# A hybrid conv-attention block on one core: the next image's group norm moved into the tail of the image before it

## The chip, the core and the metric

The kernel runs on one core of a Trainium2 chip. The metric is the device time of one execution in microseconds (us), lower is better. Five engines work from queues of their own and meet only through semaphores: PE (TensorE, matrix multiplications; PEld is its weight load), DVE (VectorE), ACT (ScalarE), POOL (GpSimd) and SP (SyncE, which issues the DMAs). An engine takes its instructions strictly in the order written, so an instruction that waits holds up all that stands behind it.

## The reference

Sixteen images of 192 channels and 32 x 32 points go one by one through the same block:

```
x = x + conv_ssm(group_norm(x, 32 groups))           # 1
t = tokens(x)
t = t + attention(layer_norm(t))                     # 2  six heads, causal
t = t + experts(layer_norm(t))                       # 3  top 2 of 4, hidden 768
conv_ssm(u): z, xBC, dt = u @ in_proj
             xBC = silu(conv3x3(xBC) + b);  dt = softplus(dt + bias)
             y = chunked scan(xBC, dt) in 8 chunks of 128 tokens
             out = (layer_norm(y) * w + b) * z @ out_proj
group_norm(v): (v - mean) / sqrt(var + 1e-5), each group over 6 channels and all points
experts(t):  sum over e of gate[e] * (gelu(t @ w1[e] + b1[e]) @ w2[e] + b2[e])
```

All is computed in float32. Where a product needs full precision and the fast matrix format carries less, both operands are split into a high and a low part and several products are summed.

## The kernel before, in words

One image takes one turn of a loop (`front(it, experts)`, written once for each engine). Part 3 of an image, the experts, is not done in that turn: it is cut into 48 feed-forward **units** (0 to 47, six to each of eight blocks), which are laid between the steps of the next image's turn. A unit `u` is: on PE five multiplications `up` into a bank of `h_ps` (L1122); on ACT two `Gelu` passes over that bank (`gelu`, L919 and L920), the second rounded to the high part; on POOL the low part `h_lo`, raw less high (L839); on PE five multiplications `down` into `y_ps` (L1155 to L1160). On PE `up(u)` stands ahead of `down(u-2)`, and `gelu(u)` waits for `down(u-2)`. After six units PE spreads a row of gate weights (`gate_row`, L1146), ACT copies it (L925), and DVE scales the sums and adds them to `acc` (`add_outputs`, L503 to L515). The last `add_outputs` of a half image tells SP to store it.

The turn around the change, in the order of time:

- **The tail** of image `it`: attention's output (`t2`, L779), its layer norm (statistics L552 and L555, root on ACT L934, scaling L783), the transposes and splits that make `ffn_in` (`split3`: PE L1182, high parts ACT L941, low parts DVE L564 and L568), the last units 44 to 47, `add_outputs(7)`, the gate scores (PE L1130 to L1132), the choice of two experts on DVE (L794 to L817, ending in `gates`), and the transposed sum that starts `acc` (PE L1182, ACT L930, which waits until the old `acc` is stored).
- **The head** of image `it + 1`: group norm. DVE takes statistics of `x_raw` (L575, L578), PE averages them over the groups twice (mean, then variance, L1204), ACT takes the root (L947), DVE scales `x_raw` (L594), ACT rounds the high parts of `x_hat` (L951, L952), DVE takes the low parts (L601, L603). Between these lie units 0 to 5 of image `it`'s experts; `gates_across` transposes `gates` (L1165) and `spread_gates` on DVE lays them out (L522 to L527).
- **The convolution stage**: seven projections of `x_hat` on PE (`proj` 0 to 6, ten L1122 each), of which 0 to 3 go through ACT into the padded `x_pad` (two slots) and 4 to 6 into `z_t`. DVE convolves 0 to 3, nine taps each (L643, then eight L645); ACT applies `Silu` (L975). A small chain for `dt` (Exp L995, Ln L1000) runs beside. Units 6 to 11 stand on PE behind `proj` 2. The scan starts when the last `Silu` is done.

Nothing schedules this at run time; the order is that of the code, and waits are on constants counted per image. PSUM banks are handed round in a list fixed beforehand (`psum_plan`): a fill of a bank waits until the fill before it was read.

## Time and profile before

| | |
|---|---|
| median of 3 runs | 6834.5 us (6831.05 to 6834.95) |
| profiled execution, its own time | 6831.1 us |
| span of its trace | 6829.3 us |
| busy PE, DVE, ACT, POOL | 5837.1, 4090.8, 3583.9, 1494.9 us |
| mean granted TensorE clock | 0.935 of full speed |
| instructions | 106089 |

The span runs from the first to the last instruction. Busy times overlap, so they don't add up; a time is gained only where an engine waits for something that ends last.

### The profile page before, as it was taken

Reading aid. Unit: us, or ns where it says so; the run is one execution under the profiler, and the core shown is the slowest. Engines: PE = TensorE matmul, PEld = TensorE weight load, DVE = VectorE, ACT = ScalarE, POOL = GpSimd, SP = SyncE. Lnnn points to the kernel's source line nnn. Section 1 sums busy time; section 2 is a strip of 40 time slices with the busy share of each in tenths; the row PEclk is TensorE's granted clock in tenths of the full one; section 3 lists DMA queues with packets and bytes.
Section 4 is the critical chain, followed back from the end, with each engine's and each line's share of the span. In section 5 each row is a group of like instructions: output and inputs, shape, how many; then the busy total and the mean of one; then the engine's idle time right before and its main releaser. Section 6 shows DMA issues by size and latency. Waiting matters only on the chain.

```text
span 6829.3 us, 106089 instructions
## 1 busy us (share of the span) xinstructions
PE 5837.1 (85%) x33712; PEld 4064.5 (60%) x33712; DVE 4090.8 (60%) x8329; ACT 3583.9 (52%) x6241; POOL 1494.9 (22%) x1252
## 2 busy tenths in 40 slices
PE   4788979889898888978889798897988889888898
PEld 3456556565656666566665666655656565666656
DVE  6556575565665647566565755657556566665752
ACT  2335555555555554545555555555555555555554
POOL 1002121221312212122131311212122121221214
PEclk9779999999998998989999999999989999899999
DMA  1000000000000000000000000000000000000000
GB/s 54 5 8 8 7 10 3 11 8 11 6 3 11 8 11 6 3 11 8 11 6 10 5 8 11 8 7 10 3 11 8 11 6 3 11 8 11 6 3 8
DMA packets 24088, 61.35 MB, mean 9 GB/s; under 512 B 5074, under 2 KB 5972, under 8 KB 23508
## 3 DMA queue, kind: packets, MB, share of 16 engines
q1 hardware_dynamic: 23508, 54.02, 2.6%
...
## 4 chain that ended last, share of the span: by engine, by line
PE 57%; DVE 24%; issue 10%; ACT 6%; DMA 1%; DVEq 1%; SPq 0%; POOL 0%; ACTq 0%; POOLq 0%
PE h_ps L1122 10%; DVE xs L645 9%; PE front_ps L1386 6%; PE front_ps L1122 5%; PE front_ps L1182 4%; PE front_ps L1370 4%; PE h_ps L1357 3%; PE front_ps L1399 3%; PE front_ps L1261 2%; PE front_ps L1316 2%; PE front_ps L1264 2%; PE y_ps L1155 2%; PE y_ps L1159 2%; PE y_ps L1160 2%; PE y_ps L1156 1%
## 5 line engine op out<-in xcount | busy, mean ns | idle before, releaser
L839 POOL TENSOR_TENSOR h_lo<-h_raw,h_hi 128x512 fp32r<-128x512 f32 x768 | 1004.8, 1313 | 4277.6 <-ACT h_hi L920 4277.6
L1122 PE MATMUL h_ps<-ffn_in,w 128*128 128x512 f32 x3840 | 1106.4, 423 | 126.9 <-issue 48.6
L919 ACT ACTIVATE h_raw<-h_ps,b 128x512 f32<-128x512 f32 x768 | 528.9, 689 | 784.2 <-PE y_ps L1160 426.2
L1122 PEld LDWEIGHTS h_ps<-ffn_in,w 128*128 128x128 f32 x3840 | 744.6, 202 | 328.7 <-ACT h_hi L920 64.6
L930 ACT ACTIVATE probs<-front_ps 128x512 f32<-128x512 f32 (+3 forms) x1152 | 506.7, 489 | 558.0 <-PE front_ps L1373 371.8
L740 DVE TENSOR_REDUCE mx<-h_ps 128x1 f32<-128x512 f32 (+1 forms) x960 | 493.2, 553 | 411.2 <-PE h_ps L1357 258.5
L645 DVE SCALAR_TENSOR_TENSOR xs<-x_pad,conv_w,xs 128x1024 f32<-128x1024 f32 (+1 forms) x512 | 650.6, 1271 | 18.3
L920 ACT ACTIVATE h_hi<-h_ps,b 128x512 fp32r<-128x512 f32 x768 | 525.0, 684 | 0.0
L1386 PE MATMUL front_ps<-probs,ones 128*32 128x512 f32 (+3 forms) x2304 | 503.0, 515 | 0.0
L1386 PE MATMUL front_ps<-probs,v_tok 128*32 128x512 f32 (+3 forms) x2304 | 503.0, 515 | 0.0
L1370 PEld LDWEIGHTS front_ps<-q_t,k_t 98*128 98x128 f32 x1152 | 217.7, 197 | 415.2 <-ACT probs L930 252.9
L1370 PE MATMUL front_ps<-q_t,k_t 98*128 98x512 f32 (+3 forms) x1152 | 434.3, 431 | 21.3 <-ACT probs L930 21.3
L1122 PE MATMUL front_ps<-x_hat,w_in 128*128 128x512 f32 x1120 | 321.9, 445 | 104.0 <-ACT x_pad L966 77.9
L1357 PE MATMUL h_ps<-k_t,q_t 96*128 96x512 f32 (+1 forms) x960 | 333.6, 411 | 43.1 <-DVE k_t L733 27.8
L919 ACT ACT_TABLE_LOAD x181 | 232.2, 1283 | 246.7 <-PE h_ps L1122 183.0
L1182 PE MATMUL front_ps<-ident,xs 128*128 128x128 f32 x768 | 139.7, 309 | 249.9 <-ACT xs L975 131.5
L1122 PEld LDWEIGHTS front_ps<-x_hat,w_in 128*128 128x128 f32 x1120 | 239.7, 218 | 172.3 <-ACT x_pad L966 85.0
L1159 PE MATMUL y_ps<-h_lo,w 128*128 128x512 f32 x768 | 315.3, 411 | 27.4 <-POOL h_lo L839 27.4
L1155 PE MATMUL y_ps<-h_hi,w 128*128 128x512 f32 x768 | 315.4, 411 | 8.9 <-DVE acc L511 8.9
L503 DVE SCALAR_TENSOR_TENSOR y_ps<-y_ps,b,gate_rows 128x512 f32<-128x512 f32 x256 | 181.3, 754 | 218.1 <-PE y_ps L1160 215.6
L1156 PE MATMUL y_ps<-h_hi,w 128*128 128x512 f32 x768 | 307.0, 400 | 0.0
L1157 PE MATMUL y_ps<-h_hi,w 128*128 128x512 f32 x768 | 305.8, 398 | 0.0
...
## 6 DMA issues: line engine op xcount, KB each, us to landing
...
```

Of the source, the lines that this page charges most:

```text
L645: last = v.scalar_tensor_tensor(conv_sum, win, w, conv_sum, ALU.mult, ALU.add)
L740: v.reduce_max(mx[:, k:k + 1], bank(("max", h, k))[:, 0:n], AXX).then_inc(S["drained_dve"], 1)
L839: p.tensor_tensor(h_lo[:, u % 2, :], h_raw[:, u % 2, :], h_hi[:, u % 2, :].bitcast(F32), ALU.subtract).then_inc(S["h_lo_ready"], 1)
L919: s.activation(h_raw[:, u % 2, :], up_ps(u), ACT.Gelu, bias=b1[:, col:col + 1])
L920: s.activation(h_hi[:, u % 2, :], up_ps(u), ACT.Gelu, bias=b1[:, col:col + 1]).then_inc(S["h_hi_ready"], 1)
L930: s.activation(dst, src, func, **kw).then_inc(S["drained_act"], 1)
L1122: last = mm(dst, l, r, start=start and i == 0, stop=stop and i == 4)
L1155: mm(y, w[:, 0:P], h_hi[:, h, :], start=ht == 0, stop=False)
L1159: mm(y, w[:, 0:P], h_lo[:, h, :], start=False, stop=ht == HT - 1)
L1357: last = mm(ps[:, 0:n], q_t[0:3 * AD, h % 2, tok(t)], k_t[0:3 * AD, h % 2, c0:c0 + n], start=True, stop=not diagonal)
L1370: last = mm(ps[:, 0:n], k_t[0:3 * AD + 2, h % 2, tok(t)], q_t[0:3 * AD + 2, h % 2, c0:c0 + n], start=True, stop=not diagonal)
L1386: last = mm(o[r:r + AD, :], w, probs[:, k % 4, 0:n], start=k < 3, stop=k in (4, 10, 11), skip_group_check=True)
```

## The change

The group norm of image `it + 1` is taken out of its own turn and laid between the steps of image `it`'s tail (the first image's is done ahead of the loop, by `first_norm` and the like). Units 0 to 5 move from the head into the convolution stage, behind projections 0 and 1; units 6 to 11 then follow behind projections 2 and 3. `group_mean`, the matrix of the averages, gets a place of its own and is loaded right behind the image. Because the last image has no next one, its turn is taken out of the loop and written once more without the added steps (`more` is false there).

```diff
+            def load_means():
+                sp.dma_start(group_mean[:], ins["group_mean"].rearrange("p (s m) -> p s m", s=2)).then_inc(S["gm_in"], 16)
...
                 load_image(it + 1)
+                load_means()
...
-            def load_means(it):
-                sp.wait_ge(S["drained_act"], read(it, ("t2t", HALVES - 1, 1)))
-                sp.dma_start(x1[:, 5:8, :].rearrange("p a b -> p (a b)")[:, 0:4 * P], ins["group_mean"]).then_inc(S["gm_in"], 16)
...
+            def gn_sums(nx, s, n):
+                if (s, n) == (0, 0):
+                    dve.wait_ge(S["x_in"], at(nx, "x_in", PER["x_in"]))
+                return v.bn_stats(gn_st[:, s, n, :], x_raw[:, s, half(n)])
+            def gn_means(nx):
+                for s in range(2):
+                    last = v.bn_aggr(gn_mv[:, s, :], gn_st[:, s].rearrange("p a b -> p (a b)"))
+                last.then_inc(S["gn_stats"], 1)
+            def gn_squares(nx, link):
+                dve.wait_ge(S["gn_filled"], at(nx, "gn_filled", 1))
+                dve.wait_ge(S["gn_stats"], at(nx, "gn_stats", 1))
+                v.tensor_copy(gn_t[:, 1, :], gn_ps["mean"])
+                v.tensor_tensor(gn_t[:, 0, :], gn_mv[:, :, 0], gn_ps["mean"], ALU.subtract).then_inc(S["gn_read"], 1)
+                dve.wait_ge(S["gn_read"], at(nx, "gn_read", 1))
+                link(v.tensor_tensor(gn_t[:, 2, :], gn_t[:, 0, :], gn_t[:, 0, :], ALU.mult))
+                v.tensor_tensor(gn_t[:, 2, :], gn_t[:, 2, :], gn_mv[:, :, 1], ALU.add).then_inc(S["gn_sq"], 1)
+            def gn_variance(nx):
+                dve.wait_ge(S["gn_filled"], at(nx, "gn_filled", 2))
+                v.tensor_scalar(gn_t[:, 3, :], gn_ps["var"], 1e-5, None, ALU.add).then_inc(S["gn_read"], 1)
+            def gn_apply(nx, link):
+                dve.wait_ge(S["gn_root"], at(nx, "gn_root", 1))
+                link(v.reciprocal(gn_t[:, 5, :], gn_t[:, 4, :]))
+                link(v.scalar_tensor_tensor(gn_t[:, 0, :], gn_t[:, 1, :], -1.0, gn_t[:, 5, :], ALU.mult, ALU.mult))
+                for s in range(2):
+                    last = v.tensor_scalar(x_raw[:, s, :], x_raw[:, s, :], gn_t[:, 5, s:s + 1], gn_t[:, 0, s:s + 1],
+                                           ALU.mult, ALU.add)
+                last.then_inc(S["xn_ready"], 1)
+            def gn_low(nx):
+                dve.wait_ge(S["xn_ready"], at(nx, "xn_ready", 1))
+                dve.wait_ge(S["xhi_ready"], at(nx, "xhi_ready", 1))
+                v.tensor_tensor(x_hat[:, C_LO, :], x_raw[:, 0, :], x_hat[:, A_HI, :].bitcast(F32), ALU.subtract)
+                low = x_hat[REST:P, B_MIX, :]
+                v.tensor_tensor(low, x_raw[REST:P, 1, :], low.bitcast(F32), ALU.subtract).then_inc(S["xhat_ready"], 1)
...
+                    if k == 2 and more:
+                        gn_variance(it + 1)
                     dve.wait_ge(S["ln_root"], at(it, "ln_root", k + 1))
...
-                    spread_gates(it)
-                dve.wait_ge(S["xn_ready"], at(it, "xn_ready", 1))
...
+                if experts:
+                    spread_gates(it)
                 dve.wait_ge(S["pad_zero"], at(it, "pad_zero", 1))
...
-                    if experts and m == 0:
-                        add_outputs(it, 0)
                     if m > 0:
                         time_steps(m)
+                    if experts and m == 1:
+                        add_outputs(it, 0)
...
+                    if more and 2 <= c < 6:
+                        last = gn_sums(it + 1, (c - 2) // 2, c % 2)
+                if more:
+                    link(last, apart=True)
+                    gn_means(it + 1)
                 row_stats(t2, "t2")
+                if more:
+                    gn_squares(it + 1, link)
                 rstd(ln_mv[:, :, 1], ln_mv[:, :, 0], 2)
                 for c in range(CH):
                     v.tensor_scalar(t2n[:, c, :], t2[:, c, :], ln_t[:, 1, c:c + 1], ln_t[:, 2, c:c + 1],
                                     ALU.mult, ALU.add).then_inc(S["t2n_ready"], 1)
+                if more:
+                    gn_apply(it + 1, link)
                 split_low("split3", ffn_in)
+                if more:
+                    gn_low(it + 1)
                 if experts:
                     add_outputs(it, 7)
...
+                with dve.Fori(1, images - 1) as it:
+                    front(it, True, True)
             if images > 1:
-                with dve.Fori(1, images) as it:
-                    front(it, True)
+                front(images - 1, True, False)
...
-                if experts:
-                    low_halves(it, range(0, 4))
...
-                    low_halves(it, range(4, 2 * HT))
+                    low_halves(it, range(0, 2 * HT))
...
+            def gn_root(nx):
+                act.wait_ge(S["gn_read"], at(nx, "gn_read", 2))
+                s.activation(gn_t[:, 4, :], gn_t[:, 3, :], ACT.Sqrt).then_inc(S["gn_root"], 1)
+            def gn_high(nx):
+                act.wait_ge(S["xn_ready"], at(nx, "xn_ready", 1))
+                s.activation(x_hat[:, A_HI, :], x_raw[:, 0, :], ACT.Copy)
+                s.activation(x_hat[:, B_MIX, :], x_raw[:, 1, :], ACT.Copy).then_inc(S["xhi_ready"], 1)
...
-                if experts:
-                    for u in range(3):
-                        gelu(it, u)
...
+                first, second = (range(k * HT, (k + 1) * HT if experts else k * HT) for k in range(2))
                 act.wait_ge(S["pad_zero"], at(it, "pad_zero", 1))
                 projected(0)
+                for u in first[:3]:
+                    gelu(it, u)
                 projected(1)
-                units = range(HT, 2 * HT if experts else HT)
-                for u in units[:3]:
+                for u in first[3:]:
                     gelu(it, u)
+                if experts:
+                    gate_row(it, 0)
                 act.wait_ge(S["conv_done"], at(it, "conv_done", 1))
                 projected(2)
-                for u in units[3:]:
+                for u in second[:3]:
+                    gelu(it, u)
+                act.wait_ge(S["conv_done"], at(it, "conv_done", 2))
+                projected(3)
+                act.wait_ge(S["dt_neg"], at(it, "dt_neg", 1))
+                s.activation(dt_tmp[:, 1], dt_tmp[:, 0], ACT.Exp).then_inc(S["dt_exp"], 1)
+                for u in second[3:]:
                     gelu(it, u)
                 if experts:
                     gate_row(it, 1)
                 silu(0)
-                act.wait_ge(S["dt_neg"], at(it, "dt_neg", 1))
-                s.activation(dt_tmp[:, 1], dt_tmp[:, 0], ACT.Exp).then_inc(S["dt_exp"], 1)
                 silu(1)
-                for m in range(3, CONV_TILES + G):
+                for m in range(4, CONV_TILES + G):
                     projected(m)
...
-                gelus(42, 43, 44, 45)
+                gelus(42, 43, 44)
                 root(2)
-                gelus(46, 47)
+                if more:
+                    gn_root(it + 1)
+                gelus(45, 46, 47)
                 if experts:
                     gate_row(it, 7)
                 split_high("split3", ffn_in)
+                if more:
+                    gn_high(it + 1)
...
+            def gn_average(nx, which, event, src):
+                pe.wait_ge(S[event], at(nx, event, 1))
+                for m in range(2):
+                    for s in range(2):
+                        last = mm(gn_ps[which][:, m:m + 1], group_mean[:, s, m * P:(m + 1) * P], src(s), start=s == 0, stop=s == 1)
+                last.then_inc(S["gn_filled"], 1)
+            def gn_mean(nx):
+                pe.wait_ge(S["gm_in"], at(nx, "gm_in", 16))
+                gn_average(nx, "mean", "gn_stats", lambda s: gn_mv[:, s, 0:1])
+            def gn_var(nx):
+                gn_average(nx, "var", "gn_sq", lambda s: gn_t[:, 2, s:s + 1])
...
-                if experts:
-                    gates_across(it)
-                    for u in range(3, HT):
-                        unit(it, u)
...
+                        if experts and (m, n) == (1, 0):
+                            pe.wait_ge(S["gt_step"], prev(it, "gt_step", 2))
                         pe.wait_ge(reader(before(("proj", m, n))), freed(it, ("proj", m, n)))
...
-                    if m == 0 and experts:
-                        finish(it, 0)
...
-                    if m == 2 and experts:
-                        for u in range(HT, 2 * HT):
+                    if experts:
+                        if m == 0:
+                            gates_across(it)
+                        if m == 2:
+                            finish(it, 0)
+                        if m == 4:
+                            finish(it, 1)
+                        for u in range(3 * m, 3 * m + 3 if m < 4 else 0):
                             unit(it, u)
-                        finish(it, 1)
...
                 piece(ups=[44], downs=[42])
+                if more:
+                    pe.wait_ge(reader(("t2", CH - 1)), read(it, ("t2", CH - 1)))
+                    gn_mean(it + 1)
                 piece(ups=[45], downs=[43])
+                if more:
+                    gn_var(it + 1)
                 piece(ups=[46], downs=[44])
                 piece(ups=[47], downs=[45], row=7)
...
+                if more:
+                    pe.wait_ge(S["gn_read"], at(it + 1, "gn_read", 2))
```

Three places show how the instructions move. First DVE's tail; before, between the scaling of the layer norm (`v_tok`) and the last `add_outputs` (`y_ps`):

```order
L783 TENSOR_SCALAR v_tok<-x,ln_t 128x192 x8
...
L564 TENSOR_TENSOR ffn_in<-front_ps,ffn_in 128x512
...
L568 TENSOR_TENSOR ffn_in<-front_ps,ffn_in 64x512
...
L503 SCALAR_TENSOR_TENSOR y_ps<-y_ps,b,gate_rows 128x512 x2
```

The same place now:

```order
L824 TENSOR_SCALAR v_tok<-x,ln_t 128x192 x8
L559 RECIPROCAL gn_t<-gn_t 128x2
...
L562 TENSOR_SCALAR x_raw<-x_raw,gn_t 128x1024 x2
...
L631 TENSOR_TENSOR ffn_in<-front_ps,ffn_in 128x512
...
L635 TENSOR_TENSOR ffn_in<-front_ps,ffn_in 64x512
L570 TENSOR_TENSOR x_hat<-x_raw,x_hat 128x1024
L572 TENSOR_TENSOR x_hat<-x_raw,x_hat 64x1024
...
L502 SCALAR_TENSOR_TENSOR y_ps<-y_ps,b,gate_rows 128x512 x2
```

The scaling of the next image stands ahead of `ffn_in`'s low parts, and the low parts of `x_hat` stand behind them, ahead of `add_outputs(7)` and all of the gate's steps.

Second PE at the turn of the loop; before (`gn_mv` and `gn_t` are the group norm's averages, `gates` the transposed choice, the rows into `h_ps` and `y_ps` units):

```order
L1122 MATMUL h_ps<-ffn_in,w 128x512 x5
L1155 MATMUL y_ps<-h_hi,w 128x512
...
L1204 MATMUL front_ps<-gn_mv,x 128x1 x4
...
L1204 MATMUL front_ps<-gn_t,x 128x1 x4
...
L1165 MATMUL front_ps<-ident,gates 32x128
```

The same place now:

```order
L1180 MATMUL front_ps<-x_hat,w_in 128x512 x5
...
L1180 MATMUL front_ps<-x_hat,w_in 128x512 x5
...
L1238 MATMUL front_ps<-ident,gates 32x128
...
L1180 MATMUL h_ps<-ffn_in,w 128x512 x5
```

The turn now begins with projection 0, and the first unit stands behind it.

Third ACT in the convolution stage, around the projection that fills the third and fourth part of `x_pad`; before:

```order
L925 ACTIVATE gate_rows<-h_ps 128x512
L975 ACT_TABLE_LOAD
L975 ACTIVATE xs<-xs,conv_b 128x1024
L995 ACT_TABLE_LOAD
L995 ACTIVATE x<-x 128x96
...
L975 ACT_TABLE_LOAD
L975 ACTIVATE xs<-xs,conv_b 128x1024
...
L962 ACTIVATE x_pad<-front_ps 64x16x32
```

And now:

```order
L1008 ACTIVATE x_pad<-front_ps 64x16x32
L1010 ACTIVATE x_pad<-x_pad 64x33
L1012 ACTIVATE x_pad<-front_ps 64x32
L1040 ACT_TABLE_LOAD
L1040 ACTIVATE x<-x 128x96
...
L966 ACT_TABLE_LOAD
L966 ACTIVATE h_raw<-h_ps,b 128x512
L967 ACTIVATE h_hi<-h_ps,b 128x512
```

The fourth fill of `x_pad` and `dt`'s Exp now stand ahead of three units, and the first two `Silu` passes (`xs`) behind them.

## Rows read from the trace of the kernel before

**Rows 1.** page: the busy line, then the chain that ended last, by engine.

```profile
PE 5837.1 (85%) x33712; PEld 4064.5 (60%) x33712; DVE 4090.8 (60%) x8329; ACT 3583.9 (52%) x6241; POOL 1494.9 (22%) x1252
...
PE 57%; DVE 24%; issue 10%; ACT 6%; DMA 1%; DVEq 1%; SPq 0%; POOL 0%; ACTq 0%; POOLq 0%
```

**Rows 2.** instructions on `x_raw` and `x_hat`: count, ns min/median/max, first and last start.

```profile
L594 DVE TENSOR_SCALAR x_raw<-x_raw,gn_t x32: 804/811/816, 71.2 to 6295.9; 128x1024 f32<-128x1024 f32 x32
...
L951 ACT ACTIVATE x_hat<-x_raw x16: 1056/1060/1062, 72.8 to 6300.8; 128x1024 fp32r<-128x1024 f32 x16
...
L603 DVE TENSOR_TENSOR x_hat<-x_raw,x_hat x16: 1222/1222/1223, 76.1 to 6304.2; 64x1024 fp32r<-64x1024 f32 x16
```

**Rows 3.** DVE at one boundary: start us, duration us, line, count [idle before <-releaser].

```profile
5864.57 0.19 DVE L817 TENSOR_TENSOR gates<-gt,ln_t 128x32 f32<-128x32 f32 x1
5868.09 2.47 DVE L575 BATCH_NORM_STATS2 gn_st<-x_raw 128x6 f32<-128x512 f32 x4 [3.33 <-issue]
...
5880.23 0.27 DVE L522 CAST gates_t<-front_ps 32x128 fp32r<-32x128 f32 x1
...
5881.08 0.68 DVE L527 TENSOR_TENSOR gates_t<-gates_s,chunk_pick 64x512 fp32r<-64x512 f32 x1
...
5892.32 0.76 DVE L643 TENSOR_SCALAR xs<-x_pad,conv_w 128x1024 f32<-128x1024 f32 x1 [3.38 <-ACT x_pad L930]
```

**Rows 4.** PE at the same boundary, columns as in Rows 3.

```profile
5859.16 2.31 PE L1182 MATMUL front_ps<-ident,x 128*128 128x128 f32 x16
5864.98 4.08 PE L1122 MATMUL h_ps<-ffn_in,w 128*128 128x512 f32 x10 [3.52 <-issue]
...
5875.03 0.98 PE L1204 MATMUL front_ps<-gn_mv,x 128*128 128x1 f32 x8
```

**Rows 5.** stretches: busy us (count) by engine, PEclk granted, DMA share, GB/s.

```profile
5865.00:5868.00 3.00, 3.00 (x7) 2.42 (x8) 0.00 (x0) 1.91 (x4) 0.00 (x0) 0.50 0.06 16
...
5903.00:5922.00 19.00, 18.18 (x76) 13.56 (x74) 18.71 (x14) 12.69 (x18) 8.14 (x6) 1.00 0.01 1
...
5927.00:5931.00 4.00, 3.88 (x9) 3.11 (x10) 3.89 (x4) 2.05 (x6) 0.00 (x0) 0.50 0.00 0
```

**Rows 6.** DVE in the tail, columns as in Rows 3.

```profile
5847.53 0.20 DVE L545 RECIPROCAL ln_t<-ln_t 128x8 f32<-128x8 f32 x1 [4.01 <-ACT ln_t L934]
...
5852.31 0.69 DVE L564 TENSOR_TENSOR ffn_in<-front_ps,ffn_in 128x512 fp32r<-128x512 f32 x1 [1.93 <-ACT ffn_in L941]
...
5855.18 0.69 DVE L568 TENSOR_TENSOR ffn_in<-front_ps,ffn_in 64x512 fp32r<-64x512 f32 x1
5856.85 1.42 DVE L503 SCALAR_TENSOR_TENSOR y_ps<-y_ps,b,gate_rows 128x512 f32<-128x512 f32 x2 [0.98 <-PE y_ps L1160]
```

**Rows 7.** ACT in the tail, columns as in Rows 3.

```profile
5846.00 1.28 ACT L934 ACT_TABLE_LOAD   x1
...
5851.59 1.24 ACT L941 ACTIVATE ffn_in<-front_ps 128x512 fp32r<-128x512 f32 x2
...
5864.66 0.60 ACT L930 ACTIVATE acc<-front_ps 128x512 f32<-128x512 f32 x1 [3.20 <-DMA out_dram<-acc]
```

**Rows 8.** PE, a unit in the tail, columns as in Rows 3.

```profile
5846.72 1.30 PE L1122 MATMUL h_ps<-ffn_in,w 128*128 128x512 f32 x5
5847.85 0.39 PE L1155 MATMUL y_ps<-h_hi,w 128*128 128x512 f32 x1
```

**Rows 9.** DVE in the convolution stage, columns as in Rows 3.

```profile
5893.11 10.53 DVE L645 SCALAR_TENSOR_TENSOR xs<-x_pad,conv_w,xs 128x1024 f32<-128x1024 f32 x8
...
5907.37 15.24 DVE L645 SCALAR_TENSOR_TENSOR xs<-x_pad,conv_w,xs 128x1024 f32<-128x1024 f32 x8
...
5936.19 6.26 DVE L645 SCALAR_TENSOR_TENSOR xs<-x_pad,conv_w,xs 128x512 f32<-128x512 f32 x8
```

**Rows 10.** POOL during the second convolution, columns as in Rows 3.

```profile
5909.49 1.29 POOL L839 TENSOR_TENSOR h_lo<-h_raw,h_hi 128x512 fp32r<-128x512 f32 x1 [1.00 <-ACT h_hi L920]
```

**Rows 11.** ACT at the convolution stage's end, columns as in Rows 3.

```profile
5942.49 0.72 ACT L975 ACTIVATE xs<-xs,conv_b 128x512 f32<-128x512 f32 x1 [1.90 <-DVE xs L645]
```

122 lines of the change are left out of this document (47 added, 75 removed).

## The prediction

> **What bounds the kernel now.** I read the page's busy line first, then its chain, then one boundary between two images on DVE, PE and ACT. PE is busy 85% of the span and DVE 60%, yet the chain that ended last is 57% PE, 24% DVE and 10% "issue" [rows 1]: no engine sets the time alone, so a stretch is worth what ends last in it. Group norm occurs 16 times, its last step starting at 76.1 us for the first image and 6304.2 us for the last, so a turn takes (6304.2 - 76.1) / 15 = 415.2 us [rows 2].
>
> At a boundary the reader should follow DVE [rows 3]. It ends `gates` at 5864.76, sits 3.33 us at the turn of the loop, and starts the first convolution at 5892.32: 27.6 us in which it does little. PE takes part in the same pause (3.52 us behind the last transposes), and then runs its first ten unit multiplications in 4.08 us [rows 4], since the granted clock is the lower level, 1.2 GHz (0.50), in that stretch [rows 5]. The head is a chain of small steps through four engines with six units stuck between them. In the convolution stage DVE is the bound: the first convolution's eight long taps take 10.53 us, the second's 15.24 us [rows 9], and the stage ends with the last `Silu` at 5943.21 [rows 11], 50.9 us after its start.
>
> **What the change removes.** The 27.6 us from `gates` to the first convolution. Nothing in it is deleted except one pair of table loads on ACT; all else must find a place in the tail or the convolution stage. I walk that one boundary with the durations of the rows, on the trace's own times.
>
> **The tail.** The four statistics of `x_raw` (2.47 us for four, [rows 3]) stand between the `t2` additions, where DVE waits for PE; I cost them at nothing, and at 2.5 us if that cover were gone. The two aggregates and the four small steps between PE's averages cost DVE about 0.9 us (estimate from steps of 0.19, [rows 3]). `root(2)` comes one unit earlier, so layer norm's own root is not late. But the second average stands on PE behind the downs of unit 43 and takes 0.98 us [rows 4], so DVE has it at about 5846.5, ACT has both roots at 5846.9, and unit 45's Gelu, which was done at 5846.0 [rows 7], comes only behind them and another table load of 1.28 us: done at 5849.5. The ups of unit 47 wait for it and start at 5849.55 instead of 5846.72 [rows 8]. The pause of about 1 us that followed on PE goes, and the splits of `ffn_in` start on ACT at 5853.8 instead of 5851.59 [rows 7]. DVE ends them at 5858.0 instead of 5855.87 [rows 6]: 2.1 us late. The two scalings of `x_raw` (0.81 us each, [rows 2]) lie in DVE's wait of 1.93 us for these splits [rows 6], at nothing.
>
> Then the low parts of `x_hat`. ACT makes the high parts behind its last split (two of 1.06 us) and ends 1.2 us after DVE is free; DVE then takes two of 1.23 [rows 2]. So `add_outputs(7)` starts 2.1 + 1.2 + 2.45 us later, less the 0.98 us that it waited for PE before [rows 6], with 0.1 for semaphores: 4.9 us later, at 5861.75. The gate's steps behind it, the store and the new sum shift with it. Tail: **+4.9 us**; `gates` end at 5869.65.
>
> **The new start.** ACT may overwrite `acc` once the store has landed: 5864.66 before [rows 7], now 5869.55. Projection 0 needs the first bank of that sum, read 1.2 us later: 5870.8. PE's loop pause of 3.52 us and DVE's of 3.33 us now lie under this wait. PE has idled, so I price projection 0 at the lower clock, 4.2 us for ten by the 4.08 of [rows 4]. `gates_across` adds 0.3 and `spread_gates` 1.5 (0.27 + 0.21 + 0.28 + 0.68, first and last in [rows 3]). The first convolution starts at 5876.95, **7.3 us** after `gates`, in place of 27.6. With the full clock it would be 2.1 us less. SP issues the matrix of the averages earlier, right behind the image, while attention's output is still being finished, so it costs nothing; if it came late, PE would stand at the first average.
>
> **The convolution stage.** It gains six units on PE, ACT and POOL. The cost on DVE is the collision that the rows show: the second convolution ran beside five low parts of 1.29 us on POOL [rows 10] and its taps took 15.24 instead of 10.53, 0.94 us lost for each. I charge 0.94 for each of three low parts beside convolution 0, three beside 1 and four beside 2 (the other two fall beside `add_outputs(0)`). Bounds: 0 and 1.29 each.
>
> [...]
>
> From the first convolution: 11.3 + 3 x 0.94 = 14.1 us, twice, `dt`'s first steps 1.0, `add_outputs(0)` 2.6 (two of 0.7 and two of 0.65): 31.9 us. All the units before it end earlier on PE. Behind it PE holds seventeen groups of five multiplications (the downs of unit 6, projection 3, units 9 to 11, projections 4 to 6, two last downs) at 1.13 us from one group to the next [rows 8], the gate row 0.5 and about 1.3 of pauses for banks: 21.0 us. ACT then ends with an eviction, two table loads of 1.28 [rows 7], Ln, and two `Silu` (0.72 for the half-size one [rows 11], about 1.15 for the other): 5.4 us. DVE meanwhile needs 15.1 + 0.9 + 6.75 + 0.75 = 23.5 us for convolutions 2 and 3 (6.26 us of long taps in [rows 9]) and the last `Silu`: 2.9 us less than PE and ACT, so here they end last. Stage: 31.9 + 26.4 = 58.3 us instead of 50.9: **+7.4 us**.
>
> **The sum.** -27.6 + 4.9 + 7.3 + 7.4 = -8.0 us for a boundary. There are 15. The one behind the first image has no units in its tail; its head is shorter and its tail less disturbed, and I take the same price. The last turn, now outside the loop, has the same steps. 15 x 8.0 = 120 us. The profiled execution took 6831.1 us (span 6829.3 and 1.8 around it), 3.4 us under the median of 6834.5, so 6711 on its own scale and **6714 us** on the median's.
>
> **Rivals.** (1) *More is lost on DVE.* If convolutions 0 and 1 run at the contended speed throughout, as convolution 1 does now (16.5 us), `add_outputs(0)` comes 4.8 us later and with it all behind: gain 3.2 a boundary, 48 in all: 6786 us. For it: POOL and ACT work beside every tap. Against: three low parts of 1.29 us cannot cover 14 us of taps. [...] (2) *More is saved.* If the clock is full at the start (2.1), and the Gelu behind the root is not what the splits wait for (2.1), gain about 12: 6654 us. For it: PE's first stretch is one long stream now. Against: it follows a pause, and 1.2 GHz follows a pause in both stretches of [rows 5] that it is granted in. (3) *Slower: the lower clock stays through the convolution stage.* PE's work there (38 groups of five and the `dt` projection, some 45 us at full clock) would double. It decides from the point where the added multiplication time on the path passes 8 us, that is if 7 of the seventeen groups behind `add_outputs(0)` run at 1.2 GHz; the whole chain there, 19 us more, gives 11 a boundary, 6999 us. For it: the stretch at 5927 us, after an idle one, is granted 0.50. Against: with PE fed by units the clock is 1.00 for 19 us [rows 5], and the new order feeds it more evenly. (4) *Nothing is gained, because the waits come back.* The averages stand in PE's queue ahead of units 45 and 46, and the low parts of `x_hat` ahead of the gate; if each round trip costs 4 us more than walked, 8 are gone: 6834 us. For it: every one of them crosses two engines. Against: the same trips in the head were walked with the same rows.
>
> **How the numbers follow.** Forecast 0.52 (its own range 6690 to 6745), rival 1 0.17, rival 2 0.15, rival 3 0.07, rival 4 0.09 (half within, some on either side). A difference below 0.2% (14 us) counts as none. Faster: 0.52 + 0.17 + 0.15 + 0.02 = 0.86; same 0.05; slower 0.09. The range 6650 to 6790 holds the forecast, rivals 1 and 2 and leaves rivals 3 and 4 out.
>
> **What would show it.** `gates` to the first convolution about 7 us, with PE's first projection waiting for ACT's sum (L986) and not for `x_hat`; DVE's `add_outputs(7)` about 21 us after the last `t2` addition instead of 16.4; unit 45's Gelu behind both roots; long taps of convolutions 0, 1 and 2 at 13 to 15 us each; the last `Silu` waiting for ACT's own loads and not for DVE. The forecast is wrong if the convolution stage takes more than 66 us, or if the tail grows by more than 9.

## The result and the profile after

The changed kernel took 6778.1 us (median of 6 runs, 6772.7 to 6783.3), the kernel before 6832.8 in the same sessions: ratio 0.9923, interval 0.9909 to 0.9937. It is 55 us (0.8%) faster; the forecast was 120 us faster. The profiled execution's span is 6779.4 us, 49.9 less than that of before.

The page of the changed kernel, the busy line and the chain that ended last, answers [rows 1]:

```profile
PE 5820.8 (86%) x33712; PEld 4047.9 (60%) x33712; DVE 4220.7 (62%) x8329; ACT 3544.6 (52%) x6210; POOL 1577.8 (23%) x1252
...
PE 61%; DVE 21%; issue 9%; ACT 7%; DMA 1%; DVEq 1%; POOL 0%; SPq 0%; ACTq 0%; POOLq 0%
```

PE does the same work. DVE and POOL have become busier (130 and 83 us) with the same number of instructions: the same instructions take longer, for DVE's taps and POOL's low parts because they now lie beside each other more often (below).

An image's turn falls into four parts, read from the instructions on DVE and ACT: from the first convolution's start to the last `Silu` (the stage), from there to the last `t2` addition (the middle), to the end of `gates` (the tail), and to the next first convolution (the head). Means over the fourteen boundaries between images with a full turn before them, in us:

| | stage | middle | tail | head | period |
|---|---|---|---|---|---|
| before | 50.0 | 313.6 | 24.7 | 28.1 | 416.4 |
| forecast, against the boundary it walked | 50.9 -> 58.3 | as before | +4.9 | 27.6 -> 7.3 | -8.0 |
| after | 62.7 | 313.4 | 29.6 | 7.3 | 413.0 |

So a boundary gives 3.4 us and not 8.0: 14 x 3.4 = 48. The first image's turn is 12.2 shorter, its start 1.8 later and the last turn, from its first convolution to the end, 8.3 longer (its stage +10.8, its tail +2.1, its middle -4.6): 48 + 12.2 - 1.8 - 8.3 = 50 us.

The head and the tail came out as the forecast had them. Timeline of the changed kernel at the boundary behind image 7 (start us, duration us, engine, line, count, idle before and its releaser), the answer to [rows 3, 4]:

```profile
3352.76 0.19 DVE L862 TENSOR_TENSOR gates<-gt,ln_t 128x32 f32<-128x32 f32 x1
3352.81 0.60 ACT L986 ACTIVATE acc<-front_ps 128x512 f32<-128x512 f32 x1 [3.15 <-DMA out_dram<-acc]
...
3354.04 4.60 PE L1180 MATMUL front_ps<-x_hat,w_in 128*128 128x512 f32 x10 [3.92 <-ACT acc L986]
...
3358.78 0.28 DVE L521 CAST gates_t<-front_ps 32x128 fp32r<-32x128 f32 x1 [5.83 <-PE front_ps L1238]
...
3360.24 0.74 DVE L677 TENSOR_SCALAR xs<-x_pad,conv_w 128x1024 f32<-128x1024 f32 x1
```

PE's first projection waits for ACT's new sum, and that for the store; nothing waits for `x_hat`. From the end of `gates` at 3352.95 to the first convolution it is 7.3 us where [rows 3] had 27.6.

The convolution stage behind it did not. DVE, POOL, PE and the stage's end on ACT in the same turn, each with the idle time before it, against [rows 9 to 11]:

```profile
3361.02 13.25 DVE L679 SCALAR_TENSOR_TENSOR xs<-x_pad,conv_w,xs 128x1024 f32<-128x1024 f32 x8
...
3374.97 15.05 DVE L679 SCALAR_TENSOR_TENSOR xs<-x_pad,conv_w,xs 128x1024 f32<-128x1024 f32 x8
...
3392.29 1.28 DVE L510 TENSOR_TENSOR acc<-y_ps,acc 128x512 f32<-128x512 f32 x2
...
3394.27 11.43 DVE L679 SCALAR_TENSOR_TENSOR xs<-x_pad,conv_w,xs 128x1024 f32<-128x1024 f32 x8
...
3420.04 0.26 DVE L659 TENSOR_TENSOR dt_t<-dt_t,x 128x96 f32<-128x96 f32 x1 [3.71 <-ACT x L1050]
```

```profile
3374.29 1.79 POOL L887 TENSOR_TENSOR h_lo<-h_raw,h_hi 128x512 fp32r<-128x512 f32 x1 [5.07 <-ACT h_hi L967]
3376.56 1.75 POOL L887 TENSOR_TENSOR h_lo<-h_raw,h_hi 128x512 fp32r<-128x512 f32 x1 [0.47 <-ACT h_hi L967]
3378.82 1.72 POOL L887 TENSOR_TENSOR h_lo<-h_raw,h_hi 128x512 fp32r<-128x512 f32 x1 [0.51 <-ACT h_hi L967]
3385.26 3.68 POOL L887 TENSOR_TENSOR h_lo<-h_raw,h_hi 128x512 fp32r<-128x512 f32 x2 [4.72 <-ACT h_hi L967]
```

```profile
3385.24 1.42 PE L1180 MATMUL h_ps<-ffn_in,w 128*128 128x512 f32 x5 [0.36 <-ACT h_hi L967]
3393.72 0.76 PE L1213 MATMUL y_ps<-h_hi,w 128*128 128x512 f32 x1 [7.06 <-DVE acc L510]
...
3395.98 4.07 PE L1180 MATMUL front_ps<-x_hat,w_in 128*128 128x512 f32 x10
```

```profile
3419.73 0.28 ACT L1050 ACTIVATE x<-x 128x96 f32<-128x96 f32 x1
...
3421.32 1.76 ACT L1021 ACTIVATE xs<-xs,conv_b 128x1024 f32<-128x1024 f32 x2
```

Five low parts lie beside the second convolution (units 3 to 7), not three: PE and ACT had run ahead of the walk. The second convolution's long taps take 15.05 us, 4.52 over the 10.53 of an undisturbed convolution, 0.90 for each part. Then PE has done all that it may do before `add_outputs(0)` and stands 7.06 us, and the ten multiplications of projection 3 take 4.07 us where a run of ten at the full clock takes 2.43 to 2.6. The stretches around it (busy us and count by engine, granted clock, DMA share, GB/s):

```profile
3384.00:3388.00 4.00, 2.30 (x9) 1.24 (x7) 3.89 (x4) 2.34 (x4) 2.74 (x2) 1.00 0.00 0
3388.00:3392.00 4.00, 0.00 (x0) 0.00 (x0) 3.90 (x7) 0.00 (x0) 0.94 (x1) 0.65 0.00 0
3392.00:3396.00 4.00, 2.28 (x6) 1.83 (x7) 3.93 (x6) 0.00 (x0) 0.00 (x0) 0.50 0.00 0
3396.00:3400.00 4.00, 4.00 (x12) 3.13 (x11) 3.93 (x3) 2.06 (x4) 1.71 (x1) 0.57 0.00 0
```

PE idles, the granted clock falls from 1.00 to 0.50 (2.4 to 1.2 GHz), and the first fifteen multiplications behind the wait pay for it. From the end of `add_outputs(0)` at 3393.57 to the last `Silu`'s end at 3423.08 it is 29.5 us; the forecast had 26.4. The first half of the stage ends at 33.3 instead of 31.9 us.

### The profile page after: what moved, and what is told of

The parts are those of the page before. It is cut to its first block, busy times and chain, and to the rows that moved or that the text cites. A ratio compares the mean times of both kernels' runs of the same rounds, so it can differ in the third digit from the quotient of the medians.

```text
span 6779.4 us, 105059 instructions
## 1 busy us (share of the span) xinstructions
PE 5820.8 (86%) x33712; PEld 4047.9 (60%) x33712; DVE 4220.7 (62%) x8329; ACT 3544.6 (52%) x6210; POOL 1577.8 (23%) x1252
## 4 chain that ended last, share of the span: by engine, by line
PE 61%; DVE 21%; issue 9%; ACT 7%; DMA 1%; DVEq 1%; POOL 0%; SPq 0%; ACTq 0%; POOLq 0%
PE h_ps L1180 10%; PE front_ps L1180 8%; PE front_ps L1445 6%; DVE xs L679 6%; PE front_ps L1255 4%; PE front_ps L1429 4%; PE h_ps L1416 3%; PE front_ps L1458 3%; PE front_ps L1320 2%; PE front_ps L1375 2%; PE front_ps L1323 2%; PE y_ps L1213 2%; PE y_ps L1217 2%; PE y_ps L1218 2%; PE y_ps L1214 2%
## 5 line engine op out<-in xcount | busy, mean ns | idle before, releaser
L887 POOL TENSOR_TENSOR h_lo<-h_raw,h_hi 128x512 fp32r<-128x512 f32 x768 | 1086.2, 1419 | 4056.1 <-ACT h_hi L967 4056.0
L1180 PE MATMUL h_ps<-ffn_in,w 128*128 128x512 f32 x3840 | 1068.1, 412 | 87.7 <-ACT h_hi L967 51.2
L1180 PEld LDWEIGHTS h_ps<-ffn_in,w 128*128 128x128 f32 x3840 | 714.3, 195 | 283.3 <-ACT h_hi L967 79.7
L986 ACT ACTIVATE probs<-front_ps 128x512 f32<-128x512 f32 (+3 forms) x1152 | 506.4, 489 | 562.1 <-PE front_ps L1432 371.3
L774 DVE TENSOR_REDUCE mx<-h_ps 128x1 f32<-128x512 f32 (+1 forms) x960 | 494.0, 553 | 412.8 <-PE h_ps L1416 258.7
L679 DVE SCALAR_TENSOR_TENSOR xs<-x_pad,conv_w,xs 128x1024 f32<-128x1024 f32 (+1 forms) x512 | 725.9, 1418 | 18.2
L1180 PE MATMUL front_ps<-x_hat,w_in 128*128 128x512 f32 x1120 | 336.9, 458 | 77.6 <-ACT acc L986 56.9
```

Source lines behind the costliest of these rows:

```text
L679: last = v.scalar_tensor_tensor(conv_sum, win, w, conv_sum, ALU.mult, ALU.add)
L774: v.reduce_max(mx[:, k:k + 1], bank(("max", h, k))[:, 0:n], AXX).then_inc(S["drained_dve"], 1)
L887: p.tensor_tensor(h_lo[:, u % 2, :], h_raw[:, u % 2, :], h_hi[:, u % 2, :].bitcast(F32), ALU.subtract).then_inc(S["h_lo_ready"], 1)
L986: s.activation(dst, src, func, **kw).then_inc(S["drained_act"], 1)
L1180: last = mm(dst, l, r, start=start and i == 0, stop=stop and i == 4)
```

## The experiments

All times are medians; each stands beside the kernel before, which the session's own median for it keeps at 6832 to 6839 us. The theory at first (A): the missing 4.5 us a boundary are the two low parts more and PE's wait with its low clock. Its rival (B, C): DVE, or the units' own chain, sets the stage's length anyway. Behind the first four runs stands a second question: does the clock of TensorE (PE) behind the stage take back what the stage saves (D), or is a shorter stage simply a shorter turn (E)?

**e1: the sums inside the second convolution.**

```
+ if experts and (m, t) == (1, 5):   # inside the taps' loop
+     add_outputs(it, 0)
- if experts and m == 1:             # behind the time step
-     add_outputs(it, 0)
```

> Only add_outputs(0) is moved: it stands inside the second convolution's nine taps, behind the sixth, not behind all nine and the first time step. Theory A (TensorE stands 7.06 us for the sums of add_outputs(0), and then runs the next multiplications at the lower clock): that wait falls under 1 us, the window behind it shows no granted clock of 0.50, the units' chain ends some 7 us earlier and VectorE's third and fourth convolution end the stage instead; stage 62.8 -> 57 to 58, that is 5 us x 15 = 75, about 6703 us (6690 to 6720). Theory B (the loss is VectorE's own, from GpSimd's lower parts beside the taps, and VectorE sets the stage's end anyway): the wait moves but the last Silu ends within 1 us of where it did, 6762 to 6780 us.

6726.9 us (ratio 0.9849, 0.9829 to 0.9870), 51 less than the changed kernel. The same wait in the turn of image 4, and DVE's last time step:

```profile
1728.81 0.47 PE L1213 MATMUL y_ps<-h_hi,w 128*128 128x512 f32 x1 [0.59 <-DVE acc L510]
```

```profile
1756.62 0.25 DVE L659 TENSOR_TENSOR dt_t<-dt_t,x 128x96 f32<-128x96 f32 x1
```

The wait is 0.59 us, DVE no longer waits for ACT's `Ln`, and the stage is 57.5 us, inside theory A's 57 to 58. The taps of the second convolution still lose to the low parts (9.30 and 5.43 us, 14.73 together), so it is PE's wait that the move takes away. But such a stage is worth 5.2 x 15 = 78 us and 51 came, less than the 58 to 88 that were forecast, because the middle grew: in the execution that was traced, to 315.1 us in eight of the thirteen turns from image 2 on and to 321.8 in five. That execution took 6751.3 us and the other three 6723 to 6729, so the median has probably fewer of the long middles.

**e2: PE kept busy in its wait.**

```
+ for _ in range(6 if u == 8 and nx is not images else 0):
+     five(up_ps(u), ...)          # the same five products, over and over
  five(up_ps(u), ...).then_inc(S["h_filled"], 1)
```

> The order is that of the changed kernel; only the five multiplications of unit 8's first projection are done seven times over, not once, so that TensorE has 6.8 us of work where it stood 7.06 us for add_outputs(0). Theory A: the multiplications behind the wait take 0.40 us each from the first on, not 0.63; from the end of add_outputs(0) to the last Silu 29.5 -> 26.7 us, so 2.8 x 15 = 42 less: about 6736 us (6728 to 6750). Theory B (the clock behind the wait costs nothing, since VectorE's taps set the end): 6770 to 6785 us.

6771.3 us (0.9917, 0.9895 to 0.9939): not to be told from the changed kernel. Yet the part that was tried behaved as in A. PE in the turn of image 8:

```profile
3376.23 8.25 PE L1180 MATMUL h_ps<-ffn_in,w 128*128 128x512 f32 x35 [0.36 <-ACT h_hi L967]
3384.75 0.47 PE L1215 MATMUL y_ps<-h_hi,w 128*128 128x512 f32 x1 [0.28 <-DVE acc L510]
...
3385.99 2.48 PE L1180 MATMUL front_ps<-x_hat,w_in 128*128 128x512 f32 x10
```

Projection 3 takes 2.48 us instead of 4.07 and the stage 60.3 instead of 62.8. The middle grew from 313.3 to 315.9 us, and the period stayed at 412.9. Of the whole, the forecast by A (6728 to 6750) fell.

**e3: two low parts taken away.**

```
- p.tensor_tensor(h_lo[:, u % 2, :], h_raw[:, u % 2, :], ...)
+ w = 8 if u in (6, 7) and nx is not images else 512
+ p.tensor_tensor(h_lo[:, u % 2, 0:w], h_raw[:, u % 2, 0:w], ...)
```

> The lower parts of units 6 and 7, those two that ran beside the last taps of the second convolution though the forecast had them behind it, are made for 8 of their 512 columns; the other columns of those two units keep what stood there, so that part of the computation is left out. Theory A: the eighth and ninth tap go from 2.2 to 1.3 us, add_outputs(0) ends 1.8 us earlier, and all behind it moves with it: 1.8 x 15 = 27, about 6751 us (6742 to 6762). Theory C (the units' chain on TensorE and ScalarE has a length of its own and would end at the same time): 6772 to 6784 us.

6778.4 us (0.9929, 0.9908 to 0.9951): as the changed kernel, which is theory C's number. But the stage shortened by 2.0 us as A said (all nine taps of the second convolution 14.04 us instead of 15.84, PE's wait 5.25 instead of 7.06); the middle grew by 2.5 on average.

**e4: `gn_low` behind `add_outputs(7)`.**

```
- if more: gn_low(it + 1)
  if experts: add_outputs(it, 7)
+ if more: gn_low(it + 1)
```

> Only gn_low of the next image is moved on VectorE: behind add_outputs(7), not ahead of it. If the forecast's reading of the tail holds (gn_low's 2.45 us and the 1.2 us for which it waits stand in the path to the store of the image before, to the start of acc and so to the next image's first projection): add_outputs(7) starts at the end of unit 47's second projection, some 2.7 us earlier, and the first convolution with it: 2.7 x 15 = 40, about 6738 us (6728 to 6752). If the path goes by the gates instead (gn_low only changes its place in it): 1.2 x 15 = 18 at most, 6758 to 6780 us.

6775.1 us (0.9925, 0.9904 to 0.9946). The forecast for this run fell: tail and head together are 1.3 us shorter, not 2.7. ACT and PE at the boundary behind image 8:

```profile
3753.07 0.23 ACT L1154 ACTIVATE gt<-gt 128x32 f32<-128x32 f32 x1 [5.50 <-DVE gt L843]
```

```profile
3756.86 4.63 PE L1180 MATMUL front_ps<-x_hat,w_in 128*128 128x512 f32 x10 [3.10 <-issue]
```

`gn_low` now held up the gates' subtraction; ACT's Exp stands in ACT's queue ahead of the new sum, the last transpositions wait for the same DVE steps, and PE's turn of the loop (3.10 us, no releaser) ended last. And even these 1.3 us, with 1.0 more in the stage, came back as 2.1 in the middle: period 412.8.

So four edits shortened the stage or the tail, and the middle, which none of them touches, took all of it back in e2 to e4 and a part of it in e1. That is where theory D comes from: the granted clock in the middle changes with the time at which the stage ends. Stretches of 30 and 32 us from the last `Silu` on (0 to 30 and 60 to 92 us behind it): first the changed kernel, then e2, then two turns of e1, that of image 4 (middle 315.1) and that of image 3 (321.9).

```profile
3423.00:3453.00 30.00, 26.23 (x199) 19.53 (x200) 17.33 (x44) 11.88 (x27) 14.83 (x14) 0.82 0.00 1
...
3483.00:3515.00 32.00, 23.63 (x148) 18.26 (x147) 20.05 (x48) 21.36 (x37) 6.53 (x5) 1.00 0.10 25
```

```profile
3411.00:3441.00 30.00, 25.83 (x199) 19.12 (x200) 17.78 (x44) 12.27 (x27) 14.81 (x14) 0.83 0.00 1
...
3471.00:3503.00 32.00, 24.25 (x127) 18.10 (x126) 19.59 (x46) 20.18 (x34) 5.25 (x4) 0.84 0.09 25
```

```profile
1759.00:1789.00 30.00, 25.96 (x201) 19.17 (x202) 18.32 (x47) 12.49 (x28) 14.84 (x14) 0.85 0.01 1
...
1819.00:1851.00 32.00, 24.07 (x135) 18.16 (x134) 19.37 (x46) 20.84 (x36) 6.08 (x5) 0.89 0.09 25
```

```profile
1343.00:1373.00 30.00, 27.25 (x154) 20.70 (x155) 14.20 (x38) 11.26 (x26) 13.68 (x13) 0.62 0.00 1
...
1403.00:1435.00 32.00, 25.66 (x150) 18.43 (x149) 19.50 (x50) 16.92 (x31) 4.57 (x4) 0.79 0.08 25
```

The code is the same in all four. In the changed kernel the second stretch is granted 1.00, in e2 0.84, in e1's two turns 0.89 and 0.79, and e1's long turns have 0.62 in the first. Time at the lower clock is twice (1 - clock) times the stretch. Worked out so, with the clock to two places as the profile prints it, for the whole middle of images 2 to 14 in both kernels and in e1 to e3 and e6 to e11 (143 turns), it runs from 16.5 to 49.4 us, and the middle follows it at 306.0 us + 0.315 for each of them, with a correlation of 0.986, and e4, e5 and e12, which the line was not drawn from, lie within 0.8 us of it: the changed kernel 23.1 us and 313.3, e2 33.3 and 315.9, e1 29.0 and 315.1 or 49.4 and 321.8. Even image 0, whose middle is the same code in every kernel with the change, took 301.4 us in e3 (129 us at the lower clock), 313.6 in the changed kernel (160) and 316.4 in e6 (160). This is a correlation so far; the runs that feed PE (e7, e8, e13 to e15) are the test of it.

**e5: e2 and e3 together.** The diffs are those two.

> The edits of e2 and e3 together: TensorE has work while it waits for add_outputs(0), and the lower parts of units 6 and 7 are made for 8 of 512 columns (the rest of those two is left out). The stage comes out at the length that the forecast had: some 58.3 us. Theory E (a shorter stage is a shorter image; e2 and e3 alone gave their 2.6 and 2.1 us back by chance): 4.5 x 15 = 68 less than the changed kernel, about 6711 us. Theory D (a few us saved in the stage are taken again behind it, where TensorE's granted clock falls to its lower level for a stretch whose length hangs on when the stage ends; an image's period stands at one of a few values, 409.6, 413.0 or 416.3 us): periods of 413.0 or 409.6, so 6778 or about 6727, and none of 408.5.

6740.7 us (0.9864, 0.9845 to 0.9882), 37 less than the changed kernel: above D's 6727, far from E's 6711. The stage came out at 59.7 us in all turns but two, for a fault of the experiment: 6.8 us of work were put into a wait that e3's edit had made shorter.

```profile
3370.80 1.28 DVE L510 TENSOR_TENSOR acc<-y_ps,acc 128x512 f32<-128x512 f32 x2
```

```profile
3373.62 0.39 PE L1216 MATMUL y_ps<-h_hi,w 128*128 128x512 f32 x1
```

PE starts 1.5 us behind the sums' end where it starts 0.15 behind it in the changed kernel; without that the stage would have the forecast's 58.3 (an estimate). The periods are 409.6 to 409.8 or 412.5 to 412.9 but for two.

**e6: 2.6 us added ahead of the first convolution.**

```
+ for c in range(4 if experts and m == 0 else 0):
+     v.bn_stats(ln_st[:, c, :], ffn_in[:, A_HI, half(c % 2)].bitcast(F32))
```

> Ahead of the first convolution VectorE does four statistics of 512 columns more, whose results nobody reads: 4 x 0.65 = 2.6 us a boundary on the path that ends the stage. Theory E: 2.6 x 15 = 39 more than the changed kernel, 6817 us, each image's period 415.6. Theory D: each period at 413.0 or 416.3, with the stage 2.6 longer and the stretch from its last Silu to the second sums shorter (413.0) or longer (416.3): 6778 or 6828 us, or between them where images differ, but no period near 415.6.

6827.1 us (0.9988, 0.9978 to 0.9998; 10 runs). The additive 6817 is missed by 10; the periods are 416.2 to 416.6 in twelve of the fourteen turns, not 415.6, as theory D has it with 6828 us (the traced execution, at 6842 us, is the longest of the ten). Head +2.4, stage -0.6, middle +2.1 (29.0 us at the lower clock).

**e7 and e8: PE kept busy ahead of the scan,** in the changed kernel and in e1.

```
+ pe.wait_ge(reader(before(("xt", 0))), freed(it, ("xt", 0)))
+ for _ in range(5):
+     five(bank(("xt", 0)), lambda w: w_1[:, w, 0:P], lambda a: ffn_in[:, a, half(0)], True)
  pe.wait_ge(S["silu_done"], at(it, "silu_done", CONV_TILES))
```

> The changed kernel, with twenty-five multiplications more on TensorE where it stands some 5.4 us between the last projection and the first transposition of the scan (into the bank that the transposition then fills; nobody reads them). Theory D: the granted clock no longer stands at 0.50 in the 11 us behind the last Silu, or for a shorter stretch; the scan's first chunk is 2 to 4 us shorter; 30 to 60 us less than 6778 if nothing behind takes it again, 6770 to 6780 if it does. Theory E (the clock there costs nothing, the other engines set the scan's pace): 6774 to 6784 us, with the first chunk as long as it was.

> e1's order (add_outputs(0) inside the second convolution) and the multiplications of e7 ahead of the scan. Theory D: the six images of e1 whose period was 416.3 (lower clock for 22 us behind the last Silu, where the others had 9) no longer stand out; all images at 409.6 or below: 6690 us or less (6670 to 6700). Theory E: as e1, 6720 to 6730 us.

e7: 6770.1 us (0.9907, 0.9891 to 0.9924): the first stretch had 6.6 us at the lower clock instead of 10.2, the later ones 3 us more. e8: 6688.2 us (0.9786, 0.9770 to 0.9803), 39 less than e1: the middle has 16.5 us at the lower clock and takes 311.7, and the period is 406.2 in all turns but those of images 1 and 14. No turn from image 2 to 14 has the 22 us at the lower clock right behind the `Silu` that e1's long turns have; that of image 1 still has 44 us in all and a middle of 320.5.

**e9, e11 and e12: the tail again.** e11 is the changed kernel and e9 is e8, each with `gn_low` behind the gates' subtraction; e12 is e9 with unit 45's Gelu ahead of both roots.

```
  v.tensor_tensor(lgt, lgt, col...., ALU.subtract).then_inc(S["gate_in"], 1)
+ if more: gn_low(it + 1)
  dve.wait_ge(S["gate_exp"], at(it, "gate_exp", 1))
```

```
- gelus(42, 43, 44)          - gelus(45, 46, 47)
+ gelus(42, 43, 44, 45)      + gelus(46, 47)
```

> The changed kernel with e9's move alone: gn_low behind the gates' subtraction. If the forecast's terms for the tail hold (1.2 us wait for gn_high and 2.45 us gn_low on the path): the first convolution 2.4 to 3.6 us earlier at each boundary, 36 to 54 less, 6724 to 6742 us; by theory D periods of 409.6 and so about 6727, or 413.0 still, where the gain is taken again behind the stage: 6770 to 6780 us.

> e8 with gn_low moved behind the gates' subtraction, into VectorE's wait for ScalarE's Exp, so that add_outputs(7) and the gates' first steps no longer stand behind it. In e4, where gn_low stood between the two, the path went by the gates' Exp, the last transpositions (they wait for the gates' first reading of PSUM) and TensorE's turn of the loop (3.1 us from the last transposition to the first projection). With both out of its way: acc 3 us earlier, the first projection and the first convolution 2.4 to 3.6 us earlier. Theory D: periods 402.8 where e8 had 406.2, 3.4 x 15 = 51 less than 6688: 6637 us (6630 to 6650). If TensorE's turn of the loop or gn_low itself (now 2.4 us behind the gates' start, ahead of the first projection) takes the place: 6675 to 6690 us.

> e9 with unit 45's Gelu ahead of the two roots on ScalarE, where it stood before the change. The forecast counted 2.1 us for its late place (the splits of the tail wait for unit 47's gate row). The roots come some 1.4 us later, units 46 and 47 some 2 us earlier: 1 to 2 us a boundary, 15 to 30 us less than e9, or nothing where the clock takes it again behind; not slower than e9 by more than 10 us.

e11: 6738.6 us (0.9863, 0.9844 to 0.9883): tail and head 2.9 us shorter, the forecast's terms for `gn_high` and `gn_low` hold, and nine of the fourteen periods are at 409.4 to 409.8. e9: 6674.9 us (0.9768, 0.9752 to 0.9785), 13 less than e8 instead of 51: its tail and head are 3.0 shorter too, but the stretch 60 to 92 us behind the `Silu` now has 3.2 to 10.2 us at the lower clock where e8 had none from image 2 on, and the period stayed at 406.1. In six of the fourteen turns it is the stage that gave most of it back, at 59.9 us instead of 57.6. The stretch in image 8, e8 and then e9:

```profile
3430.71:3462.71 32.00, 24.40 (x153) 19.33 (x154) 18.80 (x44) 20.12 (x34) 6.53 (x5) 1.00 0.09 25
```

```profile
3424.40:3456.40 32.00, 25.07 (x132) 19.43 (x133) 18.10 (x42) 19.73 (x32) 5.95 (x5) 0.84 0.09 25
```

e12: 6693.0 us (0.9798, 0.9782 to 0.9815), 18 slower than e9: the expectation fell. The roots wait for unit 45, and the scalings of `x_raw`, which took 3.40 us for two beside POOL's low parts, then stand on DVE ahead of the splits. PE waits for the first of these (2.65 us, in e9 1.74) and then works at the lower clock, 1.2 GHz, until past the last units; DVE, PE and a stretch of the same tail:

```profile
4109.03 3.40 DVE L562 TENSOR_SCALAR x_raw<-x_raw,gn_t 128x1024 f32<-128x1024 f32 x2
```

```profile
4113.09 1.97 PE L1255 MATMUL front_ps<-ident,v_tok 128*128 128x128 f32 x8 [2.65 <-DVE ffn_in L631]
```

```profile
4114.00:4118.00 4.00, 4.00 (x13) 3.32 (x13) 1.39 (x2) 3.48 (x5) 0.00 (x0) 0.50 0.00 0
```

The tail is 2.7 us longer.

**e10: the kernel before with PE kept busy ahead of the scan.** The edit of e7, seven times over.

> The kernel before, with thirty-five multiplications more on TensorE in its 8.6 us between the last projection and the scan's first transposition (as e7 does it for the changed kernel). It shows whether what e8 gained is to be had without the change. Theory D: the granted clock stands at 1.00 behind the last Silu, where it is 0.50 for 12 us; the time falls by one step of 3.4 us an image (6783) or by next to nothing, as in e7 (6825): 6780 to 6830 us. Theory E: 6834 us.

6891.0 us (1.0086, 1.0054 to 1.0119): slower, which neither theory expected. The stretches 0 to 30 and 60 to 92 us behind the `Silu` of image 8, whose middle takes 320.7 us, and the first stretch of image 7 (312.6):

```profile
3463.00:3493.00 30.00, 26.50 (x166) 19.96 (x166) 17.50 (x45) 12.09 (x27) 14.67 (x14) 0.72 0.00 1
...
3523.00:3555.00 32.00, 25.26 (x144) 18.18 (x140) 18.49 (x48) 17.50 (x31) 4.12 (x3) 0.79 0.08 25
```

```profile
3048.00:3078.00 30.00, 24.92 (x215) 18.21 (x213) 22.33 (x55) 14.17 (x33) 16.93 (x16) 1.00 0.00 1
```

With the same filling one turn has the full clock for all of the scan's first chunks, and the next falls to 0.50 some 4 us behind the `Silu`, where PE waits for other engines several times for 0.6 to 1.2 us, and stays there for 17 us. Filling one gap moves the fall, it does not remove it.

**e13 to e15: the gaps behind the scan filled too,** in e9, in the changed kernel and in the kernel before (the last two with the filling of e7 and e10).

```
+ for _ in range(8 if experts and c == CH else 0):      # ahead of the scan's last products
+     mm(front_ps[:, 1, :], w_1[:, 0, 0:P], ffn_in[:, 0, half(0)], start=True, stop=True)
+ for _ in range(9 if experts and c == 2 else 0):       # ahead of the third transposition of y
+     mm(y_ps[:, 1, :], w_1[:, 0, 0:P], ffn_in[:, 0, half(0)], start=True, stop=True)
+ if g == 2: piece(ups=[15 + n])                        # between the transpositions
+ for _ in range(1 if u in (14, 15, 16) and nx is not images else 0): five(up_ps(u), ...)
```

> e9 with TensorE's gaps 59 to 87 us behind the last Silu filled: eight multiplications ahead of the scan's last products, nine ahead of the third transposition of y (their results are written over, nobody reads them), one repetition of the first projections of units 14, 15 and 16, and those of 15 and 16 moved into the gaps between the transpositions. Over eleven runs and 143 images the stretch from the last Silu to the last of the second sums was 306.0 us + 0.315 x the us that TensorE spent at the lower clock in it. Theory D: the 3 to 10 us at the lower clock 60 to 92 us behind the Silu go, the stretch is some 311 us in every image, so that e9's shorter tail counts: period 57.6 + 311 + 33.8 = 402.6, 3.6 x 15 = 54 less than e9's 6675: 6621 us (6610 to 6640). If the periods stay at a step whatever is filled: 6670 to 6680; if the added work holds the other engines up: above 6680.

> The changed kernel with the multiplications of e7 and e13's filled gaps. Theory D: stage 62.8, tail and start 36.9 as in the changed kernel, the stretch between them 311 instead of 313.2: period 410.9, some 31 less than 6778: 6747 us (6735 to 6760). If the periods stay at a step: 6770 to 6780.

> The kernel before with e10's multiplications ahead of the scan and e13's filled gaps. Theory D: the images of e10 with 16.8 and 13.4 us at the lower clock no longer occur; stage 50, tail and start 53, the stretch 310 to 311: period 414, 6795 to 6810 us, so that the change is worth 3.4 x 15 = 50 us with the clock held as it was without. If it is not the clock: 6830 to 6895 us.

e13: 6635.2 us (0.9702, 0.9684 to 0.9719), 143 less than the changed kernel and 203 less than the one before beside it (6838.6), the fastest here. Its forecast (6610 to 6640) was met in the sum, but by other parts: the stage was 59.8 us in most turns and not 57.6, the middle 309.5 and not 311. e14: 6728.1 us (0.9836, 0.9819 to 0.9853), 50 less than the changed kernel and 7 below the range that was forecast, as the middle came out at 310.0 and not 311. e15: 6796.9 us (0.9941, 0.9924 to 0.9957), 42 less than the kernel before beside it, within its range; but four of its thirteen turns from image 2 on still have 17 us at the lower clock right behind the `Silu`, which the forecast had ruled out, and a middle of 314.0 to 314.4. The stretches 0 to 30 and 60 to 92 us behind the `Silu` of image 8 in e13:

```profile
3350.00:3380.00 30.00, 25.09 (x205) 18.35 (x204) 18.82 (x49) 13.25 (x32) 15.67 (x15) 0.94 0.01 1
...
3410.00:3442.00 32.00, 31.10 (x186) 24.61 (x185) 18.66 (x43) 19.71 (x33) 6.59 (x5) 1.00 0.10 26
```

The second is granted 1.00 in every turn of the three kernels from image 2 to 14. Where 12.8 to 13.7 us at the lower clock were left, the middle took 308.9 to 309.9 us (the line above says 310.0 to 310.3), and e13's period is 402.8 where e9 had 406.1. Nothing but multiplications whose results are thrown away was added here, and the place of two units changed, so the clock in the middle is the cause of most of what was given back; the move of the two units was not run alone, and the up to 1.2 us by which these turns lie under the line may be its own. With the gaps filled in both, the medians are 6796.9 - 6728.1 = 69 us apart, the two traced executions 53, and the change alone is worth 55: with four executions of each, these are not to be told apart.

## Why the prediction was wrong

*The step that failed* is the sum of the convolution stage: "31.9 + 26.4 = 58.3 us instead of 50.9: +7.4 us". It measured 62.7 on average, and 50.0 before (the walked boundary had one of the longer turns of before, 50.9; nine of the fourteen took 49.4 or 49.5): +12.7 and not +7.4. Inside it:

- "I charge 0.94 for ... three beside 1": five stood there. The price held (0.90 measured), the count did not, since the walk gave PE and ACT of the first six units the pace of the taps; they ran ahead, and units 6 and 7 followed before `add_outputs(0)`. +1.4 to the end of the sums; e3 takes 2.0 out of the stage.
- "All the units before it end earlier on PE" was right, and it was the warning that I passed over: what ends early stands idle. PE stood 7.06 us and 0.50 was granted behind it, which I had priced for the start of the image and, as rival 3, only for the whole chain. "Behind it PE holds seventeen groups ... at 1.13 us": three of them (the downs of unit 6 and projection 3) took longer, and with PE kept busy the stage is 2.5 us shorter (e2). 29.5 instead of 26.4.
- That PE and ACT, and not DVE, end the stage came as forecast: DVE waited 3.71 us for `Ln`.

The term put at nothing is thus PE's wait for `add_outputs(0)` with the lower clock behind it; with e1's order, in which that wait is 0.59 us, the stage is 57.5. e2 and e3 together (e5) bring it to 59.7.

*The step that is missing* is that a stage's length does not come through to the period as it is. The forecast took the middle as unchanged; so it was, 313.4 for 313.6, but that was luck: e2, e3 and e4 each saved 1 to 2.5 us and the period stayed at 413. Between e1 (stage 57.5, 6727 us) and e5 (59.8, 6741 us) a stage of 58.3 would stand at some 6731 us (an estimate), in the forecast's own range of 6690 to 6745, but not at 6714. The measured 6778 lies outside that range and inside the wide one.

*What held.* The removed head and the new start (7.3 for 7.3), with PE's first projection at the lower clock, 4.60 us for ten. The tail, +4.9 for +4.9, with the terms for `gn_high` and `gn_low` (e11) and with the matrix of the averages early enough. The two scalings of `x_raw` came at nothing as said, though they took 3.36 us beside two low parts where [rows 2] give 0.81 each: DVE waits for the splits behind them anyway. The late unit 45 is real, but its old place, tried in e12, cost more. `gates` to the first convolution, the waits of L986 and the taps of the first two convolutions (13.25 and 15.05 us) came as listed; those of the third took 11.43 and not 13 to 15, since fewer than the four low parts charged lay beside them. The list had a stage over 66 us as its sign of failure, and 62.7 stayed under it, so the sign was set too wide.

*The rivals.* The time is nearest to rival 1 (6786), but not for its reason: the convolutions did not run at the contended speed throughout. Rival 3's mechanism occurred at a small scale, three groups of five instead of seventeen.

The Trainium skill, page "SBUF — State Buffer", section "Who interferes with whom", says that a DVE instruction with two SBUF inputs contends with a GpSimd instruction that reads SBUF, and that whichever issues first holds the shared ports for its whole length while the other fully blocks. The trace agrees that the two hold each other up: beside the second convolution DVE lost 0.90 us for each part, not the part's 1.29, and the parts themselves took 1.72 to 1.84 us instead of 1.29 [rows 10], so both sides paid. The miss is in the count of the parts and not in their price.

*What stays open*: what decides, turn by turn, at which of the short waits in the middle the clock falls. The runs show that it changes with the stage's end, that it can alternate between turns of one execution (e1, e10, e15), and that with the gaps fed the stretch 60 to 92 us behind the `Silu` keeps the full clock (e13 to e15), though the first 30 us did not in four turns of e15. They do not give a rule by which e10's 16.8 us could have been foretold, nor do they show why the stage itself is 2.3 us longer in some turns of e9 and most of e13.
